# Attention scores of a head's first 128 rows: the high and the low keys side by side in one product, the halves added by VectorE

### Which function is being tuned?

```python
q_lat = jnp.einsum('bhsd,hdr->bhsr', q_nope, wuk)                 # 128 latent dims
scores = jnp.einsum('bhsr,btr->bhst', q_lat, c_kv) \
       + jnp.einsum('bhsd,btd->bhst', q_rope, k_rope[:, 0])
scores = scores / jnp.sqrt(jnp.float32(DN + DR))
scores = jnp.where(causal, scores, jnp.finfo(scores.dtype).min)
probs = jax.nn.softmax(scores, axis=-1)
```

### What does the change do?

For the first 128 rows of a head (`i == 0`), the high and low keys now lie next to each other in one tile. One product of 256 columns multiplies the high latent queries with both, and writes the high half to columns 0 to 127 and the low half to columns 384 to 511 of bank 2, which no block used. The product of the low queries with the high keys (128 columns) stays alone, and a second product of 256 columns does the rotary part with both halves of its keys. VectorE first adds the low half and the mask into a new tile `low_mask`, then adds that to the high half where it added the mask before. The keys stay at the same places in SBUF; the other three blocks are as before.

```diff
-        kvT = [sb(f"kvT{i}", [P, 2, SEQ], F32R) for i in range(2)]
-        kr = [sb(f"kr{i}", [P, 2, SEQ], F32R) for i in range(2)]
+        kvT_both = sb("kvT", [P, 2, 2, SEQ], F32R)
+        kr_both = sb("kr", [P, 2, 2, SEQ], F32R)
+        kvT, kr = ([both[:, i] for i in range(2)] for both in (kvT_both, kr_both))
...
-                    for i in ORDER:
+                    for i in ORDER[:-1]:
                         bk, c0 = SBANK[i]
                         dst = ps[:, bk, c0:c0 + P * (i + 1)]
                         rows, keys = slice(P * i, P * i + P), slice(0, P * (i + 1))
...
+                    both = ps[:, 2, :].rearrange("p (a k) -> p a k", a=SB)[:, 0:SB:SB - 1, :]
+                    rows = keys = slice(0, P)
+                    nc.tensor.matmul(both, qlat[0][:, h, rows], kvT_both[:, :, u, keys], start=True, stop=False)
+                    nc.tensor.matmul(both[:, 0, :], qlat[1][:, h, rows], kvT[0][:, u, keys], start=False, stop=False)
+                    nc.tensor.matmul(both, q_rope[:, h, rows], kr_both[:, :, u, keys], start=False, stop=True).then_inc(scores_ready, 1)
...
                         dve.wait_ge(scores_ready, 3 * m + min(k + 1, 3))
-                        nc.vector.tensor_tensor(diag, diag, cmask[:], ALU.add).then_inc(masked, 1)
+                        by = cmask
+                        if i == 0:
+                            by = low_mask
+                            nc.vector.tensor_tensor(low_mask[:], ps[:, bk, SEQ - P:SEQ], cmask[:], ALU.add).then_inc(joined, 1)
+                            dve.wait_ge(joined, m + 1)
+                        nc.vector.tensor_tensor(diag, diag, by[:], ALU.add).then_inc(masked, 1)
```

More of the change, by code:

```diff
@@ L224, in decoder_program @@
         cq = [sb(f"cq{i}", [P, 2, KQ, SEQ], F32R) for i in range(2)]
-        kvT = [sb(f"kvT{i}", [P, 2, SEQ], F32R) for i in range(2)]
-        kr = [sb(f"kr{i}", [P, 2, SEQ], F32R) for i in range(2)]
+        kvT_both = sb("kvT", [P, 2, 2, SEQ], F32R)
+        kr_both = sb("kr", [P, 2, 2, SEQ], F32R)
+        kvT, kr = ([both[:, i] for i in range(2)] for both in (kvT_both, kr_both))
+        for name in ("kvT", "kr"):
+            start[name + "0"], start[name + "1"] = start[name], start[name] + 8 * SEQ
         kv = [sb(f"kv{i}", [P, 2, SB, KVL], F32R) for i in range(2)]
@@ L291, in decoder_program @@
         rstd1, rstd2, shift1, shift2 = (sb(name, [P, 1], F32) for name in ("rstd1", "rstd2", "shift1", "shift2"))
+        low_mask = sb("low_mask", [P, P], F32)
         spare = place["at"]
@@ L348, in decoder_program @@
         filled, drained = sem("filled"), [sem(f"drained{k}") for k in range(RING)]
-        scores_ready, masked, neg_max = sem("scores_ready"), sem("masked"), sem("neg_max")
+        scores_ready, joined, masked, neg_max = sem("scores_ready"), sem("joined"), sem("masked"), sem("neg_max")
         exp_done, inv_done, norm_done = sem("exp_done"), sem("inv_done"), sem("norm_done")
```

### Where does the old version spend its time?

One profiled execution on the slowest core, in us unless ns is written; L12 is line 12 of the kernel. 1 busy time (PEld: TensorE's weight loads), 2 busy tenths in 40 slices (PEclk: granted clock), 3 DMA queues, 4 the chain that ended last, 5 costly groups with the idle time before them and its releaser, 6 DMA issues.

```text
span 2550.9 us, 37884 instructions
## 1 busy us (share of the span) xinstructions
PE 2472.0 (97%) x13656; PEld 2123.4 (83%) x13656; DVE 1713.0 (67%) x3539; ACT 1532.6 (60%) x3277; POOL 572.4 (22%) x480
## 2 busy tenths in 40 slices
PE   8999999999999999999999999999999999978897
PEld 6888888888888888888888888888888888866786
DVE  4566666666777765556877766566777777776665
ACT  5655555655666665555666665556665656556563
POOL 3201110221112131211111231311212111363452
PEclk9999999999999999999999999999999999989899
DMA  8344444452422345334323345235232343511143
GB/s 314 103 163 159 142 144 159 140 177 100 134 98 81 104 139 185 110 117 133 96 84 104 122 133 190 100 105 175 96 103 81 120 129 126 173 54 58 59 149 99
DMA packets 168984, 322.42 MB, mean 126 GB/s; under 512 B 20320, under 2 KB 78432, under 8 KB 166240
## 3 DMA queue, kind: packets, MB, share of 16 engines
q1 hardware_dynamic: 168800, 320.00, 38.0%
HBM read 250.74 MB, written 69.21 MB: 125 GB/s over the span
## 4 chain that ended last, share of the span: by engine, by line
PE 83%; ACT 7%; DVE 6%; POOL 2%; issue 1%; DMA 0%; SPq 0%; DVEq 0%; POOLq 0%
PE ps L723 23%; PE ps L596 10%; PE ps L737 9%; PE ps L810 6%; PE ps L580 5%; PE ps L613 5%; PE ps L697 3%; PE ps L667 3%; PE ps L665 3%; PE ps L668 3%; PE ps L666 3%; PE ps L664 3%; PE ps L687 2%; PE ps L757 2%; ACT prob L934 1%; ACT r_turn L913 1%
## 5 line engine op out<-in xcount | busy, mean ns | idle before, releaser
L723 PE MATMUL ps<-wvo,outT 128*128 128x512 f32 x3072 | 744.9, 396 | 7.3 <-DVE cq L1295 3.3
L723 PEld LDWEIGHTS ps<-wvo,outT 128*128 128x128 f32 x3072 | 566.0, 188 | 136.2 <-issue 13.7
L934 ACT ACTIVATE prob<-ps,nmax 128x512 f32<-128x512 f32 (+3 forms) x512 | 268.0, 526 | 337.6 <-DVE nmax L1240 331.7
L1315 DVE TENSOR_TENSOR y<-ps,y 128x512 f32<-128x512 f32 x512 | 329.9, 680 | 65.2 <-PE ps L723 61.9
L1615 POOL TENSOR_TENSOR r_turn<-r_turn,sin 128x512 f32<-128x512 f32 x64 | 82.8, 1293 | 991.9 <-ACT r_turn L913 991.9
L596 PE MATMUL ps<-cq,wabs 128*128 128x512 f32 x1152 | 298.6, 403 | 0.3 <-DVE cq L1295 0.3
L941 ACT ACTIVATE prob<-prob,rinv 128x512 f32<-128x512 f32 (+3 forms) x512 | 246.2, 552 | 59.7 <-DVE rinv L1492 59.7
L737 PEld LDWEIGHTS ps<-pT,kv 128*128 128x128 f32 x1536 | 245.4, 188 | 35.5 <-DVE y L1315 4.8
L737 PE MATMUL ps<-pT,kv 128*128 128x512 f32 (+3 forms) x1536 | 262.2, 320 | 7.5 <-DVE y L1315 4.1
L1240 DVE TENSOR_REDUCE nmax<-ps 128x1 f32<-128x512 f32 (+3 forms) x512 | 251.6, 491 | 17.5
L596 PEld LDWEIGHTS ps<-cq,wabs 128*128 128x128 f32 x1152 | 208.1, 189 | 39.9 <-issue 0.6
(11 more groups left out here) (172 smaller groups left out, 4539.2 us busy)
## 6 DMA issues: line engine op xcount, KB each, us to landing
wvo<-keep_o SPq DMA_DIRECT2D x192, 512.0 KB, 5.3
wabs<-keep_q SPq DMA_DIRECT2D x288, 192.0 KB, 2.5
keep_o<-wvo SPq DMA_DIRECT2D x64, 512.0 KB, 5.3
wv_raw<-wvp SPq DMA_DIRECT2D x16, 1152.0 KB, 6.9
keep_q<-wabs SPq DMA_DIRECT2D x96, 192.0 KB, 2.8
pw_raw<-wdm SPq DMA_DIRECT2D x30, 512.0 KB, 3.8
wq_raw<-wqp SPq DMA_DIRECT2D x32, 256.0 KB, 2.6
y<-x SPq DMA_DIRECT2D x4, 2048.0 KB, 10.5
```

What stands on the lines that cost most here:

```text
L723: last = nc.tensor.matmul(dst, outT[oi][:, p % 2, hh, P * i:P * i + P], wvo[wi][:, hh, SEQ * g:SEQ * g + SEQ], start=(hh == 0 and c == 0), ...
L934: nc.scalar.activation(prob[:, PCOL[i]:PCOL[i] + P * (i + 1)], ps[:, bk, c0:c0 + P * (i + 1)], ACT.Exp, bias=nmax[:, i:i + 1], accum_out=r ...
L1315: nc.vector.tensor_tensor(dst, full(name), dst, ALU.add).then_inc(drained[bank_of(name)], 1)
```

### How long did it take before?

| what | value |
|---|---|
| time, median of 3 runs (lowest to highest) | 2549.3 us (2548.05 to 2551.91) |
| the profiled execution: its time | 2552.69 us |
| the profiled execution: its span | 2550.9 us |
| TensorE matmuls busy | 2472.0 us, 97% of the span |
| VectorE busy | 1713.0 us, 67% |
| ScalarE busy | 1532.6 us, 60% |
| GpSimd busy | 572.4 us, 22% |
| mean granted TensorE clock | 0.989 |
| chain that ended last, by engine | PE 83%, ACT 7%, DVE 6%, POOL 2% |

### What did the forecast say?

The prediction took the head steps to be bound by TensorE. From 2549.3 us it subtracted 19 us saved on TensorE and added 1.5 us for waits, giving about 2532 us, between 2527 and 2542 us.

### Did it help?

Change in run time: -0.43%.

| what | before | after |
|---|---|---|
| time, median of 6 runs each | 2549.78 us | 2538.14 us |
| lowest to highest | 2547.66 to 2551.91 | 2536.22 to 2543.12 |
| ratio, 95% interval | | 0.9957 (0.9944 to 0.997) |
| span of the profiled execution | 2550.9 us | 2537.7 us |
| TensorE matmuls busy | 2472.0 us | 2451.4 us |

The kernel became faster by 0.43%, 11.6 us. TensorE's busy time fell by 20.6 us and VectorE's rose by 29.2 us.

What follows compares the result with a forecast made beforehand.

Steps and rivals of the forecast that it cites:

- VectorE's extra add: One more 128x128 add a head on VectorE: about 0.29 us, 0.33 us with its wait, 42 us in all, within VectorE's free time.
- What a head saves on TensorE: First 128 rows' score block: five products at 0.50 us become three at 0.35 us, saving 0.15 us a head, 19 us.
- What the waits take back: Steps where cross attention crowds VectorE, and where a batch changes: 1 to 2 us taken off the gain, 1.5 us in the sum.
- TensorE busy for 465.68 of 470 us: Head steps: TensorE's matmuls fill the stretch, so time taken from its queue should come off the end nearly whole.
- the tail behind the heads: The part of the kernel after the last head: claimed not to change.
- The rival of the prediction: Scores' maxima come late, no slack in any head: 0.18 us x 128 = 23 us added, about 2572 us; slower by over 0.2%: 0.04.

### Why was the prediction right in the end and wrong on the way?

The forecast was 2532 us, between 2527 and 2542 us, and faster with a chance of 0.88. Measured were 2538.14 us. The direction and the range held; the gain was 11.6 us, where 17 us stood in the sum. Two terms were mis-sized, in opposite directions, and that the time lies inside the range is luck: with TensorE's real saving of 28 us and the forecast's 1.5 us for waits it would have been 2523 us, and with the forecast's 19 us and the real 16.4 us of waits 2547 us, both outside.

**The main cause: TensorE's queue gets shorter in every head, but in every second head another chain ends just behind it.** The gain comes from the two products that fall away: with VectorE's extra add left out the kernel took 2537.2 us, no different within the noise, and with the extra add alone it took 1.7 us more than the kernel before. TensorE's saving came to 28 us, and more than half of it turned into waits. Between the first score products of successive heads, in one profile of each kernel, 15.1 us of it are left. In 42 of the 63 odd heads the distance to the next head hardly changed, which takes away 9 us, and 8 heads became longer, which takes away 4 us. What holds most of the 42 is ScalarE's work: with its four copies for the rotary part (`r_turn`) cut to half their columns in both kernels, 38 of the 42 gained, the odd heads together 10.5 instead of 3.4 us, and the change was worth 15.9 instead of 11.6 us.

**What a head saves on TensorE was put too low.** The forecast took 0.50 us for the five narrow products and 0.35 us for the three new ones, 0.15 us a head and 19 us in all. In the heads that nothing held back it was mostly 0.227 us in the later batches and 0.193 us in the first, 28 us for 128 heads. The failed step was to end the measure of the block at the start of the next line, and to read the 0.06 us between the first two products as the price of one that shares its weights. The traces speak against that: in the kernel after, the second product of 256 columns starts 0.06 us behind one with other weights, and the next product follows 0.18 us later, so the two take 0.24 us. A short gap is a lead that is paid back behind it. The five narrow products left TensorE behind as well: the 24 output products that follow them took 5.52 us, and 5.44 us after the change. Counted with this, five products cost about 0.58 us and three cost 0.36 us, so each costs 0.11 to 0.12 us, whether it has 128 or 256 columns. The block streams 640 columns in both kernels, so what was saved came with the two products that fell away. The Trainium skill bears on this in "TensorE: Matmul & The Clock Gate", section "Back-to-back issue gap": the spacing of products in a stream comes from the weight load and the product together. By that rule two pairs fewer save time at the same number of columns, and the trace agrees (0.58 and 0.36 us). The Trainium skill's figures for that stream, 81 ns for 128 columns and 131 ns for 512, are not reached by this kernel's float32r products: about 116 ns and 227 ns here, and the measurement decides.

**What the waits take back was put far too low.** The forecast took off 1 to 2 us, with the words that nobody must be made late, and looked for the latecomer at VectorE. 28 us were to be had, and 11.6 us came, so 16.4 us were taken back. The step that failed was to read "TensorE busy for 465.68 of 470 us" as "a shorter TensorE queue makes a shorter step". A wait of a few tenths of a microsecond in a weight load is hidden in that figure: a matmul of 512 columns is shown for 0.39 us, while the next starts 0.23 us after it, so one that starts 0.1 us late leaves no gap. The Trainium skill states of TensorE, in "Perfetto Trace Analysis", section "Tensor Engine Instruction (MATMUL, LD_WEIGHTS)", that the end which the profile shows is computed and not observed. In this trace such waits are seen in the weight loads: those for VectorE's low part of the absorbed weights grew from 1.7 to 3.7 us over 11 times, while the list of the matmuls' own waits has no such row.

In the first batch it is shown link by link. The step's chain starts with the exponential of the last 128 rows, whose scores are made first, in products that the change does not touch. From there ScalarE has 2.35 us of copies, three more exponentials and the cast of the absorbed weights, and VectorE its subtraction, until the bank is freed into which TensorE wants to write its third output block. In head 9 (counted from 0) TensorE came 0.19 us earlier and waited 0.34 instead of 0.15 us. The copies are made for a pair of heads and stand in every second step, so it is every second head that stays as long as it was. In the later batches the odd heads behave alike, and most of them gain 0.12 to 0.23 us from the change when the copies are cut in both kernels. Of the waits behind them, those of the weight loads for the cross attention's transposed input grew from 3.8 to 5.1 us over 6 heads and were gone with the shorter copies. Those for the next batch's query latents, before the output products, grew from 5.0 to 5.8 us over 4 heads, and with the shorter copies 2.5 us of them were left; these 4 heads still gained nothing. Without VectorE's extra add both stayed as long (5.1 and 5.9 us). In some odd heads no such wait shows, and there the last link stays open.

The forecast also let the tail behind the heads unchanged. It took 349.8 us before and 351.5 us after, in one execution each, and 349.4 us in the changed kernel without the extra add; whether that is the change or the execution stays open.

**VectorE's extra add was judged rightly.** It was put at 0.29 us with 0.33 us to the next instruction, 42 us in all, inside slack. The new add took 281 ns; alone on the kernel before it cost 1.7 us (between nothing and 4.6 us), and it lengthens seven heads of the changed kernel by 0.28 to 0.34 us each, where VectorE's queue is already late.

**The rival of the prediction** let that add make every head longer, for 2572 us. Only seven of 128 became longer by it.

### What carries over to other kernels?

When a full engine gets less to do, ask in each kind of step which other chain ends just behind it, and where that chain starts: if it starts ahead of the work that was shortened, the gain turns into a wait, and the step is as long as it was. Look for it in small waits (0.1 to 0.3 us, here in the weight loads) and in successive steps one by one, since kinds of steps that alternate are mixed in every mean. And price a short product by a whole run of them together with what follows, not by single gaps.

### What did the runs show that was not expected?

ScalarE is busy for 60% of the span, and cutting 0.85 us from its work in 63 of 128 steps, about 54 us of copies in all, made the kernel before 18.3 us faster, nearly all of it in 24 steps; VectorE is busy for 67%, and 36 us of adds more on it, in all 128 steps, cost 1.7 us. A product of 256 columns whose operand and whose target both lie in two pieces of 128 columns took the same 0.12 us from start to start as one in one piece, and the whole block of two such products and one of 128 columns 0.36 us.
